# A Perceiver block on one core: the branch of a convergence test moves from VectorE to GpSimd, and the clip behind the next tile's first update

### What does this kernel compute?

```python
def sparsemax(x):
    x = x - jnp.max(x, axis=-1, keepdims=True)
    zs = -jnp.sort(-x, axis=-1)
    rho = jnp.arange(1, x.shape[-1] + 1, dtype=x.dtype)
    cssv = jnp.cumsum(zs, axis=-1) - 1.0
    k = jnp.maximum(jnp.sum(zs > cssv / rho, axis=-1, keepdims=True), 1)
    tau = jnp.take_along_axis(cssv, k - 1, axis=-1) / k.astype(x.dtype)
    return jnp.clip(x - tau, 0.0)

# 16 heads of 16; all biases present
scores = jnp.einsum('bhqd,bhkd->bhqk', qh, kh) * scale
out = jnp.einsum('bhqk,bhkd->bhqd', sparsemax(scores), vh)
x = x + out @ Wo + bo                       # layer 1, q from layernorm(x), k and v from the context
x = x + window_attention(layernorm(x))      # layer 2, window 7, softmax
x = x + mixture_of_experts(layernorm(x))    # layer 3, the best 2 of 8 experts, gelu
```

### What does the change do?

The flag is copied by VectorE in a step of its own between sums00 and sums01. GpSimd waits for that copy and for the last update of the tile, loads the flag as a value, branches, and holds the general search (rewritten for it, with adds that halve the row in place of an accumulator, and a buffer of its own); then it signals "checked", for which clip0 waits. In the list PASS, clip0 stands behind update0 of the next tile, and clip1 and weights0 behind sums10.

```diff
@@ -47,8 +47,8 @@
 
 
 PASS = [
-    ("M", "sums00"), ("C", "turn2"), ("M", "sums01"), ("B", "flag"), ("B", "clip0"), ("M", "update0"), ("C", "attend2"),
-    ("B", "clip1"), ("B", "weights0"), ("M", "sums10"), ("B", "weights1"), ("F", "stats"), ("C", "proj"),
+    ("M", "sums00"), ("C", "turn2"), ("B", "flag"), ("M", "sums01"), ("M", "update0"), ("B", "clip0"), ("C", "attend2"),
+    ("M", "sums10"), ("B", "clip1"), ("B", "weights0"), ("B", "weights1"), ("F", "stats"), ("C", "proj"),
     ("M", "sums11"), ("B", "attend"), ("F", "norm"), ("M", "update1"), ("M", "sums20"), ("F", "queries"),
     ("B", "out"), ("C", "norm3"), ("F", "keys"), ("B", "norm2"), ("M", "sums21"), ("M", "update2"),
     ("F", "scores0"), ("C", "router"), ("B", "qkv"), ("F", "xb"), ("M", "sums30"), ("F", "scores1"),
@@ -195,7 +195,9 @@
         off = sb("off", [P, 1])
         off16 = sb("off16", [P, BT * NJ])
         far = sb("far", [P, 1])
+        general = sb("general", [P, 64])
         flag = sb("flag", [P, 1], U32)
+        over0 = sb("over0", [P, 2, LC])
 
         aT = sb("aT", [P, BT * G, KC, 2, P])
         oT = sb("oT", [P, KC, P])
@@ -622,9 +624,11 @@
                 last.then_inc(*emptied(step))
 
         def dve_back(dve, step, t, n, i):
+            if step == "flag":
+                dve_flag(dve, t)
             if step in ("clip0", "clip1"):
                 if step == "clip0":
-                    dve_general_run(dve, t, i)
+                    dve.wait_ge(*due("checked", t))
                 dve_clip(dve, int(step[-1]), t, i)
             if step in ("weights0", "weights1"):
                 for m in range(G * int(step[-1]) + 1, G * int(step[-1]) + G, 2):
@@ -755,39 +759,52 @@
             dve.wait_ge(*due("off_step", t, 2))
             dve.tensor_scalar(far[:, :], off[:, :], OFF_BY, 1.0, ALU.is_gt, ALU.mult).then_inc(sem("off_step"), 1)
 
-        def dve_general_run(dve, t, i):
+        def dve_flag(dve, t):
             dve.wait_ge(*full("fl", t))
+            if after_first(t):
+                dve.wait_ge(*due("checked", t - 1))
             dve.tensor_copy(flag[:, :], ps("fl")[:, 0:1]).then_inc(*emptied("fl"))
-            dve.wait_ge(*read_out("fl", t))
-            parted(dve)
-            rows_far = dve.value_load(flag[0:1, 0:1], min_val=0, max_val=P)
-            with dve.If(rows_far > 0):
+
+        def pool_general_run(pool, t, i):
+
+            pool.wait_ge(*read_out("fl", t))
+            pool.wait_ge(*due("update_step", t, level(EVALS - 1, LEVELS[-1] - 1)))
+            parted(pool)
+            rows_far = pool.value_load(flag[0:1, 0:1], min_val=0, max_val=P)
+            with pool.If(rows_far > 0):
                 u = u_it[:, EVALS, :, :].rearrange("p b j -> p (b j)")
                 s = s_sb[i][:, :, :, :].rearrange("p b j k -> p (b j) k")
-                jk = [junk[:, m // NJ, m % NJ, :] for m in range(ND)]
-                gt = tmp[:, :, :].rearrange("p m j -> p (m j)")
-                dve.tensor_tensor(gt[:, 0:BT * NJ], st[i][:, :, :, 1].rearrange("p b j -> p (b j)"), st[i][:, :, :, 4].rearrange("p b j -> p (b j)"), op=ALU.add)
-                dve.drain()
-                dve.tensor_scalar(u, gt[:, 0:BT * NJ], -0.5, 1.0 / LC, ALU.mult, ALU.add)
-                dve.drain()
-                with dve.Fori(0, NEWTON):
-                    for j0 in range(0, BT * NJ, len(jk)):
-                        js = range(j0, min(j0 + len(jk), BT * NJ))
-                        for j in js:
-                            dve.scalar_tensor_tensor(out=jk[j - j0], in0=s[:, j, :], scalar=u[:, j:j + 1], in1=zeros[:, :],
-                                                     op0=ALU.add, op1=ALU.max, accum_out=gt[:, j:j + 1])
-                        dve.drain()
-                        for j in js:
-                            dve.tensor_scalar(jk[j - j0], jk[j - j0], 0.0, 0.0, ALU.is_gt, ALU.add, accum_out=gt[:, 16 + j:17 + j])
-                        dve.drain()
-                    dve.tensor_scalar(gt[:, 32:48], gt[:, 16:32], 1.0, 1.0, ALU.max, ALU.mult)
-                    dve.drain()
-                    dve.reciprocal(gt[:, 48:64], gt[:, 32:48])
-                    dve.drain()
-                    dve.scalar_tensor_tensor(out=gt[:, 64:80], in0=gt[:, 0:16], scalar=-1.0, in1=gt[:, 48:64], op0=ALU.add, op1=ALU.mult)
-                    dve.drain()
-                    dve.tensor_tensor(u, u, gt[:, 64:80], op=ALU.subtract)
-                    dve.drain()
+                gt = general[:, :]
+                both = gt[:, 0:32].rearrange("p (a j) -> p a j", a=2)
+                pool.tensor_tensor(gt[:, 0:BT * NJ], st[i][:, :, :, 1].rearrange("p b j -> p (b j)"), st[i][:, :, :, 4].rearrange("p b j -> p (b j)"), op=ALU.add)
+                pool.drain()
+                pool.tensor_scalar(u, gt[:, 0:BT * NJ], -0.5, 1.0 / LC, ALU.mult, ALU.add)
+                pool.drain()
+                with pool.Fori(0, NEWTON):
+                    for j in range(BT * NJ):
+                        pool.tensor_scalar(over0[:, 0, :], s[:, j, :], u[:, j:j + 1], 0.0, ALU.add, ALU.max)
+                        pool.drain()
+                        pool.tensor_scalar(over0[:, 1, :], over0[:, 0, :], 0.0, 1.0, ALU.is_gt, ALU.mult)
+                        pool.drain()
+                        half = LC // 2
+                        while half > 1:
+                            pool.tensor_tensor(over0[:, :, 0:half], over0[:, :, 0:half], over0[:, :, half:2 * half], op=ALU.add)
+                            pool.drain()
+                            half //= 2
+                        pool.tensor_tensor(both[:, :, j:j + 1], over0[:, :, 0:1], over0[:, :, 1:2], op=ALU.add)
+                        pool.drain()
+                    pool.tensor_scalar(gt[:, 32:48], gt[:, 16:32], 1.0, 1.0, ALU.max, ALU.mult)
+                    pool.tensor_scalar(gt[:, 0:16], gt[:, 0:16], 1.0, 1.0, ALU.subtract, ALU.mult)
+                    pool.drain()
+                    pool.tensor_tensor(gt[:, 32:48], gt[:, 32:48], nhalf[:, 0:1].to_broadcast([P, 16]), op=ALU.pow)
+                    pool.drain()
+                    pool.tensor_tensor(gt[:, 48:64], gt[:, 32:48], gt[:, 32:48], op=ALU.mult)
+                    pool.drain()
+                    pool.tensor_tensor(gt[:, 48:64], gt[:, 0:16], gt[:, 48:64], op=ALU.mult)
+                    pool.drain()
+                    pool.tensor_tensor(u, u, gt[:, 48:64], op=ALU.subtract)
+                    pool.drain()
+            pool.sem_inc(sem("checked"), 1)
 
         def dve_clip(dve, b, t, i):
             for j in range(NJ):
@@ -827,6 +844,8 @@
                 pool.tensor_tensor(xb[i][:, :], xin[i][:, :], bor[:, :], op=ALU.add).then_inc(sem("xb"), 1)
 
         def pool_back(pool, step, t, n, i):
+            if step == "flag":
+                pool_general_run(pool, t, i)
             if step == "out":
                 ln_rstd(pool, 1, t)
                 pool.tensor_tensor(x1b[:, :], x1[:, :], bpr[:, :], op=ALU.add).then_inc(sem("x1b"), 1)
```

### Where does the old version spend its time?

One profiled execution on the slowest core, in us unless ns is written; L12 is line 12 of the kernel. 1 busy time (PEld: TensorE's weight loads), 2 busy tenths in 40 slices (PEclk: granted clock), 3 DMA queues, 4 the chain that ended last, 5 costly groups with the idle time before them and its releaser, 6 DMA issues.

```text
span 729.1 us, 13411 instructions
## 1 busy us (share of the span) xinstructions
PE 494.4 (68%) x4092; PEld 417.5 (57%) x4093; DVE 405.7 (56%) x1541; ACT 358.6 (49%) x1145; POOL 169.8 (23%) x299
## 2 busy tenths in 40 slices
PE   2636388588488488458869766386616999979940
PEld 1424366566366376345757555375416999979930
DVE  1364868878877887766987986844440111101113
ACT  0279578678569569556767766621201122211100
POOL 3300512321320511502312321201460011010025
PEclk9956597598798798669669859688556999999975
DMA  7100520100100100793000000000020445370114
GB/s 232 36 1 1 195 74 0 38 2 0 38 2 1 37 2 3 256 349 121 2 1 2 1 2 1 1 2 0 30 87 30 146 157 188 114 259 29 44 46 141
DMA packets 32743, 48.71 MB, mean 67 GB/s; under 512 B 3744, under 2 KB 25248, under 8 KB 32672
## 3 DMA queue, kind: packets, MB, share of 16 engines
q1 hardware_dynamic: 23904, 24.28, 10.2%
q0 software_dynamic: 5888, 20.97, 8.2%
q10 hardware_dynamic: 2880, 2.62, 1.1%
HBM read 29.65 MB, written 18.22 MB: 66 GB/s over the span
## 4 chain that ended last, share of the span: by engine, by line
PE 39%; issue 17%; DVE 14%; POOL 13%; ACT 9%; DMA 4%; DVEq 1%; SPq 1%; POOLq 0%; ACTq 0%
PE bank L1045 9%; PE bank L1055 8%; ACT junk L581 6%; PE bank L406 5%; PE bank L393 3%; POOL guess L812 3%; PE bank L460 3%; DVE scores L794 2%; DVE st_scores L694 2%; PE bank L323 2%; POOL scores L1159 2%; PE bank L349 2%; DVE junk L707 2%; POOL a L840 2%; PE bank L341 2%
## 5 line engine op out<-in xcount | busy, mean ns | idle before, releaser
L581 ACT ACTIVATE junk<-scores,u_it 128x256 bf16<-128x256 f32 x440 | 217.0, 502 | 39.6 <-POOL u_it L816 31.7
L707 DVE SCALAR_TENSOR_TENSOR junk<-scores,u_it,zeros 128x256 bf16<-128x256 f32 x200 | 93.6, 517 | 10.2 <-issue 7.0
L581 ACT ACTIVATION_READ_ACCUMULATOR junk<-scores,u_it 128x1 f32 x440 | 85.8, 195 | 0.0
L1045 PE MATMUL bank<-xn1T,wup 128*128 128x128 f32 x608 | 75.6, 286 | 5.6 <-issue 5.6
L1045 PEld LDWEIGHTS bank<-xn1T,wup 128*128 128x128 f32 x608 | 75.2, 202 | 7.3 <-issue 6.4
L1061 ACT ACTIVATE scores<-bank 128x512 f32<-128x512 f32 x38 | 22.7, 597 | 113.1 <-PE bank L1045 113.1
L1055 PE MATMUL bank<-wdn,scores 128*128 128x256 f32 x304 | 68.9, 380 | 0.0
L460 PE MATMUL bank<-ident,a 128*64 128x128 f32 x128 | 28.4, 415 | 56.8 <-POOL a L840 56.8
L393 PE MATMUL bank<-ident,scores 128*128 128x128 f32 x256 | 46.1, 364 | 23.6 <-DVE scores L794 23.6
L1055 PEld LDWEIGHTS bank<-wdn,scores 128*128 128x128 f32 x304 | 56.3, 190 | 7.0 <-issue 0.2
L393 PEld LDWEIGHTS bank<-ident,scores 128*128 128x128 f32 x256 | 44.1, 197 | 25.1 <-issue 14.2
(11 more groups left out here) (149 smaller groups left out, 953.6 us busy)
## 6 DMA issues: line engine op xcount, KB each, us to landing
wup<-in_upT POOLq DMA_DIRECT2D x8, 1024.0 KB, 5.5
wdn<-in_downT POOLq DMA_DIRECT2D x8, 1024.0 KB, 8.0
lists<-zeros SPq DMA_DIRECT2D x1, 8192.0 KB, 27.4
ctxT<-in_ctxT SPq DMA_DIRECT2D x8, 512.0 KB, 3.8
results<-zeros SPq DMA_DIRECT2D x1, 3968.0 KB, 38.9
xn<-lists SPq DMA_DIRECT2D x20, 128.0 KB, 2.1
results<-xn ACTq DMA_DIRECT2D x20, 128.0 KB, 1.8
xin<-in_x SPq DMA_DIRECT2D x8, 128.0 KB, 2.1
```

Source lines behind the costliest of these rows:

```text
L581: last = act.activation(junk[:, b, j, :], s_sb[i][:, b, j, :], ACT.Relu, bias=u_it[:, it, b, j:j + 1], accum_out=f_it[:, it, b, j:j + 1])
L707: last = dve.scalar_tensor_tensor(out=junk[:, b, j, :], in0=s_sb[i][:, b, j, :], scalar=u_it[:, it, b, j:j + 1], in1=zeros[:, :], op0=ALU. ...
L1045: last = mm(bank[f // 4][:, (f % 4) * P:(f % 4 + 1) * P], wup[i][:, kk, f * P:(f + 1) * P], xeT[:, kk, :], start=(kk == 0), stop=(kk == KC ...
```

### How long did it take before?

| what | value |
|---|---|
| median of 3 runs | 730.28 us (728.5 to 730.31) |
| the profiled execution, its own time and its span | 730.8 us, 729.1 us |
| TensorE matmul busy | 494.4 us (68%) |
| VectorE busy | 405.7 us (56%) |
| ScalarE busy | 358.6 us (49%) |
| GpSimd busy | 169.8 us (23%) |
| the chain that ended last, by engine | PE 39%, issue 17%, DVE 14%, POOL 13%, ACT 9% |
| VectorE idle ahead of the clip (L794) for "issue" | 8.4 us, 5 times |

### What did the forecast say?

Pipelined tile passes, some 57 us each, were taken to set the pace through a chain of waits around the clip, no engine full. 730.3 + 12.5 - 4 + 0.5 gave about 739 us; predicted 738 us, range 728 to 744.

### What happened to the run time?

The edit cost 2.5% of the run time.

The changed kernel takes 749.21 us (median of 4 runs, 745.34 to 750.62) against 730.29 us before (4 runs, 728.5 to 730.94): a ratio of 1.025, with a 95% interval of 1.0212 to 1.0289. That is 18.9 us slower. The way was forecast, the size was not: the range ended at 744 us.

A forecast was written before the change was run, and what follows sets the result against it.

The forecast's parts named there:

- two tiles at the head of the loop: Tiles where VectorE is late by its own refetch: clip starts 1 to 2 us sooner, about 2 us won each, 4 us.
- the last tile: Last of the eight tiles: no next update there to hide the branch on GpSimd, 0.5 us lost.
- the price of GpSimd's branch: GpSimd ahead of the clip: idle with four microseconds for its branch, so the price stays hidden, except 0.5 us in the last tile.
- a row of the fifth tile: Loop-head reading applied to two tiles: VectorE 5.66 and 3.08 us idle, ScalarE waiting 7.87 us, so the update could go ahead.
- the five tiles priced at 12.5 us: First, second, fourth, sixth and seventh tile: each loses 2.5 us by the later clip, 12.5 us lost.
- The later clip: Clip behind the first update, which waits for ScalarE's sums: first half starts 2.9 us later, 2.5 us of it lost.
- The strongest way to the other side: ScalarE's earlier second evaluation fills idle 1.27 and 1.11 us, later clip absorbed, stalls saved: about 725 us; chance of faster 0.16.

### Why was the prediction wrong in size?

The forecast was a slowdown to 738 us, with a range that ended at 744, made up of 12.5 us lost in five tiles by a clip that starts later, 4 us won in two tiles at the head of the loop, and 0.5 us lost in the last tile. Measured was 749.21 against 730.29 us. The main cause of the 18.9 us is the new order: the first half of the clip stands behind the next tile's first update, which waits for ScalarE. With that order alone, and the branch still on VectorE, the kernel took 745.03 us against 729.64, which is 15.4 us. With the new order and the branch on GpSimd, but nearly nothing to jump over, it took 741.05 us against 729.64, which is 11.4 us. So the order costs 11.4 us with a branch that is nearly free and 15.4 us with VectorE's own, and GpSimd's jump over its long search makes the last 7.5 us of the 18.9.

That cause was forecast. What failed is the price of GpSimd's branch, put at nothing in seven tiles and at 0.5 us in the last, and a row of the fifth tile that was taken to hold for the third. With the short jump the kernel's 741.05 us lies inside the range. Term by term, from the ends of the tiles' attention in the two traces: the five tiles priced at 12.5 us lost 5.0, 2.9, 1.1, 1.4 and 1.7 us, 12.2 together. That this sum fits is luck, since the first tile lost twice its price, and only 1.3 us with the short jump. The two tiles at the head of the loop lost 3.4 us where 4 were to be won, and the last lost 3.6 in place of 0.5.

**The later clip was right in kind and about right in size.** I said that the clip would start 2.9 us later, since the update waits for ScalarE's sums, and that 2.5 us of it would stay. In the five steady tiles (the second, third, fourth, sixth and seventh) the clip starts 4.41 us behind the flag in place of 1.37, so 3.04 us later. From the start of TensorE's transposes to the end of the attention it then takes 11.36 us in place of 12.44, which gives 1.08 us back. That leaves 1.96 us a tile. How much comes back differs from tile to tile, 0.3 us in the second and 1.5 us in the sixth, because the transposes now set the end and take 6.38 us in the one, at a granted clock of 0.57, and 5.15 us in the other, at 0.71. With only the clip put back ahead of the update, the kernel with the new order fell from 745.03 to 736.18 us, still 6.5 us above the kernel before.

**That two tiles at the head of the loop would win 4 us was wrong, and as a term of the sum this is the largest miss, 7.4 us.** The third tile and the fifth head the two turns of the loop. VectorE sat idle for 5.66 us at a loop's head only behind the back edge, that is in the fifth. In the third, the flag and the clip looked as in all others (1.54 us from one to the other), and I took its rows to be those of the fifth. The third tile lost 2.07 us. The fifth lost 1.29 us, although the mechanism that I gave for it exists: with the short jump the same tile won 2.77 us. In the changed kernel the update did go ahead, 1.4 us behind the flag, and then the clip waited 4.97 us for GpSimd. The chain of waits of the changed kernel in that tile (start us, us, what; POOLq is GpSimd's sequencer, L774 the branch and L807 the signal) reads

```profile
324.08 0.04 POOLq L774
324.12 5.70 issue
329.83 0.03 POOLq L807
```

The compare takes 0.04 us, then nothing happens for 5.7 us, and then comes the semaphore. Instead of 4 us won, 3.4 us were lost in these two tiles: in the fifth for GpSimd's branch, in the third for the misread row.

**That GpSimd's branch would stay hidden held in five tiles and failed in three.** I priced it by VectorE's, 1.3 us, and saw four microseconds of room. In the steady tiles GpSimd signals 3.4 to 3.8 us behind the flag's copy and the clip starts 0.6 to 1.1 us behind that: hidden, but barely. In the first, the fifth and the last tile the clip waits for it by 2.2, 5.0 and 3.2 us, 10.4 us in all. The step that failed is the price, taken from the other engine: a branch over the search written for GpSimd, some 335 instructions, is not a branch over VectorE's some 50. Making the jump short took the waits down to 1.2 us and the time from 749.2 to 741.05 us, by 7.5 us in the distances from the kernel before. For the last tile I had said 0.5 us; it lost 3.57 us, of which 2.2 us are the clip that starts 3.37 us behind the flag in place of 1.17.

What the trace shows inside such a jump is a load of code. From the compare to the semaphore in the sixth tile, the DMA queues of the changed kernel hold only this (q14 is the instruction queue: packets, MB, share of the DMA time):

```profile
DMA packets 1, 0.01 MB, mean 3 GB/s; under 512 B 0, under 2 KB 0, under 8 KB 0
...
q14 instruction: 1, 0.01, 0.9%
```

The jump is over in 2.4 us there. In the fifth tile, in the 5.7 us of the chain above, the queues are full with a fill of 3,968 KB:

```profile
DMA packets 1927, 2.00 MB, mean 351 GB/s; under 512 B 0, under 2 KB 1924, under 8 KB 1924
...
q14 instruction: 2, 0.02, 0.7%
```

In the first tile, where it took 6.1 us, they carry the experts' weights at 370 GB/s. That full queues make the load slow is read from these three places and was not tried by itself. The third tile runs the same code as the fifth, with quiet queues, in 2.8 us; but the fifth has two packets of the instruction queue in its gap and the third one, so more code to load may be a part of the difference. The first tile has one packet, as the sixth has, and takes 6.1 us. The Trainium skill, in "Runtime: NRT & Kernel Launch", section "Instruction fetch mechanics", says that a taken branch whose target lies outside the window of code held by the engine forces a DMA fetch before execution goes on. The trace agrees: there is a packet of the instruction queue in each of the eight gaps of the changed kernel, and none in the eight gaps of 0.2 us with the short body. In the whole execution there are 58 such packets, against 41 before and 35 with the short body.

**The strongest way to the other side rested on something real.** The prediction had named one way to a faster kernel, of some 725 us. It said that ScalarE's earlier second evaluation would fill its idle 1.27 and 1.11 us. With that move alone, the second evaluation ahead of the second half of the clip and of the transposes, the kernel took 726.88 us against 729.98, a ratio of 0.9951 (0.9937 to 0.9966). It is the one part of the change that wins, and the later clip buried it. Moving the flag and the branch (on VectorE) ahead of three of VectorE's sums, alone, cost 11.1 us (741.04 against 729.98): VectorE then waits for the flag with work in hand and does that work on the path to the clip. In the new order that move cost nothing that the trace shows, since VectorE waits for ScalarE ahead of the update anyway, by 0.61 to 1.08 us in the steady tiles with its own branch and by 2.06 to 2.16 us with GpSimd's. The new order with the flag in its old place was not run.

The two halves are not independent. The branch on GpSimd with the old order took 752.94 us against 729.64, 23.3 us more, since the clip then waits for it in every tile, 3.54 us in the sixth. The new order covers that wait with the update, at a price that is larger than the 1.3 us of branch that it was to free on VectorE.

### What carries over to other kernels?

Work for another tile may fill the time in which an engine waits, as the second evaluation did on ScalarE for 3.1 us. But the step that feeds the next engine's long work (here the clip, for TensorE's transposes) should stay ahead of anything that waits for a third engine: behind such a wait it started 3.04 us later. Ask of every stage that is put earlier in an in-order list what the engine will now do behind it, between its result and its reader: three small sums there cost 1.2 us in each tile. A branch has to be priced by what it jumps over, not by the branch on another engine, and as far as the three places above show, also by what the DMA queues carry at that moment. A row holds for the tile in which it was read: here a row of the fifth tile, behind the loop's back edge, was taken to hold for the third, at the same loop's head.

### What did the runs show of the hardware?

- A branch on GpSimd over some 335 instructions takes 2.4 to 2.8 us from the compare to the next instruction when the DMA queues are quiet, and 5.7 and 6.1 us in two places where they move 351 and 370 GB/s. Over two instructions it takes 0.2 us, in the same places of the kernel too.
- VectorE's branch over its shorter search varies too. From the flag to the clip it is 1.15 to 1.54 us in the steady tiles and 3.24 us in the fifth, with 348 GB/s on the queues and a packet of the instruction queue among them. Full queues alone do not make it long: in the first tile it is 1.43 us, and the 0.25 us from the compare to the clip have 410 GB/s on the queues but no such packet. With the flag one step earlier in the list, the same branch left VectorE idle for 4.26 us in the fifth tile.
- Loading the flag into a register takes about 0.3 us in most tiles on either engine, 0.5 us in the first, but 0.94 and 0.95 us in the fifth.
- One transpose of 128x128 on TensorE takes 421 ns at a granted clock of 0.50 and 273 ns at 1.00. The same 32 transposes took 5.07 to 6.51 us in the kernel before by when the clock rose. In the third, fourth and sixth tile of that kernel it cost nothing, since the attention ended 12.41 us behind the first transpose in all three.
